# Twenty-two expert steps of image 0 inside image 1's scan, and a reordered middle

### What does this kernel compute?

```python
x = conv_block(x)                          # windowed attention and a GELU MLP, 128 channels, 32x32
t = to_tokens(x)                           # 1024 tokens an image
t = t + mamba_both_ways(ln(t))             # two directions:
#   xs, z = split(xn @ in_w.T);  xs = silu(conv4(xs));  dt, B, C = split(xs @ x_proj.T)
#   dt = softplus(dt @ dt_w.T + b);  dA = exp(dt*A);  dBu = dt*B*xs
#   h[t] = dA[t]*h[t-1] + dBu[t];  y = sum_s(h*C) + xs*D;  out = (y*silu(z)) @ out_w.T
xm = ln(t)                                 # experts:
probs = softmax(xm @ gate_w + gate_b);  cw = keep_top2(probs)
for e in range(8):                         # dense: every expert on every token
    acc += cw[:, e] * (gelu(xm @ W1[e] + b1[e]) @ W2[e] + b2[e])
t = t + acc
```

### What was edited?

The steps of image 0's experts in image 1's scan go from 16 to 22: steps 15, 17, ... 27 of the scan hold two, the others to 29 one. The 10 steps left are spread over the output stages. In the middle, conv 0 of image 1 is moved ahead of image 0's second norm, and image 0's logits and gate rows are moved behind image 1's convolved 1 and softplus. The DMAs that doubled the first chunks of dt and u become three copies on ScalarE, and two on VectorE with one on GpSimd. In the halved steps that open a new sum of states, the second half of that sum is issued one step later. GpSimd makes products in image 0's scan from step 17 on instead of 15.

```diff
-THIRDS_AT, POOL_FROM = 10, 15
-E_SCAN, E_SLAG = 15, 2
+THIRDS_AT, POOL_FROM = 10, 17
+E_SCAN, E_IN, E_SLAGS = 15, 22, (2, 3)
-E_BESIDE = 2, 2, 2, 4, 2
+E_BESIDE = 2, 2, 2, 2, 2
...
-    between = [("ln3 centered", 1), ("ln3 rstd", 1), ("out_proj", 0), ("ln5 centered", 0), ("ln5 rstd", 0),
-               ("project 0", 1), ("logits", 0), ("gates 0", 1), ("gates 1", 1), ("gate rows", 0), ("conv 0", 1)]
+    between = [("ln3 centered", 1), ("ln3 rstd", 1), ("out_proj", 0), ("project 0", 1), ("ln5 centered", 0), ("conv 0", 1),
+               ("ln5 rstd", 0), ("gates 0", 1), ("gates 1", 1)]
     order += [(st, img, 0) for st, img in between]
     order += [("project 1", 1, 0), ("conv 1", 1, 0)]
     for st in LAST:
         order += [(st, 1, 0)]
+        if st == "convolved 1":
+            order += [("logits", 0, 0)]
+        if st == "softplus":
+            order += [("gate rows", 0, 0)]
...
+def e_steps(img, k):
+    if img == 0 or k < E_SCAN:
+        return range(0)
+    at = [min(E_IN, (3 * (j - E_SCAN) + 1) // 2) for j in (k, k + 1)]
+    return range(*at)
...
             for img in range(IMAGES):
                 bc_store(img, 0)
                 c_load(img, 0)
-                double_first(sp, img, 0)
-                double_second(sp, img, 0)
                 bc_store(img, 1)
-                sp.wait_ge(dup[1], signal(dup[1], img, DUPS))
                 c_load(img, 1)
                 ...
                 if img == 0:
                     weights(0, range(NW))
...
             def scan(img, k):                                   # TensorE
+                parted = [j for j in (k - 1, k - 2) if halved(img, j) and at_step(j)[2] == 0]
                 if halved(img, k) and k < STEPS:
                     spread_half(img, k, 1)
-                if in_scan(img, k):
-                    hidden(0, k - E_SCAN)
+                if k - 2 in parted:
+                    sum_states(img, k - 2, (1,))
+                for i in e_steps(img, k):
+                    hidden(0, i)
                 ...
                 if k >= 1:
-                    sum_states(img, k - 1)
-                if in_scan(img, k - E_SLAG):
-                    summed(0, k - E_SLAG - E_SCAN)
+                    sum_states(img, k - 1, (0,) if k - 1 in parted else range(HALVES))
+                for hf, lag in enumerate(E_SLAGS):
+                    for i in e_steps(img, k - lag):
+                        if i // EHALF == hf:
+                            summed(0, i)
...
             def scan_begins(img, k):                            # ScalarE
-                double_first(act, img, 1)
-                double_second(act, img, 1)
+                low, high = slice(0, CG), slice(CG, 2 * CG)
+                act.wait_ge(dt_ready, signal(dt_ready, img, HALVES))
+                act.activation(dt[0][low, 1, :], dt[0][high, 0, :], ACT.Copy).then_inc(dt_copied, 1)
+                act.activation(dt[0][high, 1, :], dt[0][high, 0, :], ACT.Copy).then_inc(dt_copied, 1)
+                act.wait_ge(dt_copied, signal(dt_copied, img, 2))
+                act.wait_ge(u_ready, signal(u_ready, img, HALVES))
+                act.activation(dt[0][high, 0, :], dt[0][low, 0, :], ACT.Copy).then_inc(dt_copied, 1)
                 act.wait_ge(a_done, 1)
                 decays(img, 0)
...
+            def u_copies(img, k):                               # VectorE
+                low, high = slice(0, CG), slice(CG, 2 * CG)
+                dve.wait_ge(u_ready, signal(u_ready, img, HALVES))
+                dve.tensor_copy(u[0][low, 1, :], u[0][high, 0, :]).then_inc(u_copied, 1)
+                dve.wait_ge(u_copied, signal(u_copied, img, 2))
+                dve.tensor_copy(u[0][high, 0, :], u[0][low, 0, :]).then_inc(u_copied, 1)
...
+            def u_copies(img, k):                               # GpSimd
+                high = slice(CG, 2 * CG)
+                pool.wait_ge(u_ready, signal(u_ready, img, HALVES))
+                pool.tensor_copy(u[0][high, 1, :], u[0][high, 0, :]).then_inc(u_copied, 1)
+                pool.wait_ge(u_copied, signal(u_copied, img, 3))
```

More of the change, by code:

```diff
@@ L80 @@
 PRE = ["project 0", "gates 0", "conv 0", "project 1", "conv 1",
-       "convolved 0", "gates 1", "x_proj 0", "dt 0", "convolved 1", "softplus", "x_proj 1", "dt 1", "scan begins"]
-LAST = ["convolved 0", "x_proj 0", "dt 0", "convolved 1", "softplus", "x_proj 1", "dt 1", "scan begins"]
+       "convolved 0", "gates 1", "x_proj 0", "dt 0", "convolved 1", "softplus", "x_proj 1", "u copies", "dt 1", "scan begins"]
+LAST = ["convolved 0", "x_proj 0", "dt 0", "convolved 1", "softplus", "x_proj 1", "u copies", "dt 1", "scan begins"]
 IN_ORDER = ["project 0", "gates 0", "project 1", "gates 1"], ["project 0", "gates 0", "gates 1", "project 1"]
@@ L116, in schedule @@
         order += [(st, 1, 0)]
+        if st == "convolved 1":
+            order += [("logits", 0, 0)]
+        if st == "softplus":
+            order += [("gate rows", 0, 0)]
     order += [("scan", 1, k) for k in range(STEPS + 1)]
-    i = EHALF
+    i = E_IN
     for st, steps in zip(POST, E_BESIDE):
-        order += [(st, 1, 0)] + experts(0, range(i, i + steps), begin=EHALF)
+        order += [(st, 1, 0)] + experts(0, range(i, i + steps), begin=E_IN)
         i += steps
-    order += experts(0, range(i, HSTEPS + LAG), begin=EHALF)
+    order += experts(0, range(i, HSTEPS + LAG), begin=E_IN)
     order += experts(1, range(HSTEPS + LAG))
@@ L176, in dve_products @@
     return SPP * spreads(img, k) - pool_products(img, k)
-def in_scan(img, k):
-    return img == 1 and E_SCAN <= k < E_SCAN + EHALF
+def e_steps(img, k):
[3 more added lines that the diff above has]
+    return range(*at)
 def at_chunk(k):
@@ L353, in expert_bank @@
         def expert_bank(img, i):
-            return 1 + i % 4 if img else H_BANKS[i % 2] if i < EHALF else 4 + (i - EHALF) % 3
+            return 1 + i % 4 if img else H_BANKS[i % 2] if i < E_IN else (6, 4, 7)[(i - E_IN) % 3]
         def sum_bank(img, i):
-            return S_BANK if img == 0 and i < EHALF else ACC[i // EHALF]
+            return ACC[i // EHALF] if img else S_BANK
         def hx(img, i):
-            return (hx_scan if img == 0 and i < EHALF else hx_late)[i % NX]
+            return (hx_scan if img == 0 and i < E_IN else hx_late)[i % NX]
         cw_dram = nc.dram_tensor("cw_dram", [IMAGES, EXPERTS, N], F32, kind="Internal").ap()
@@ L404, in build @@
         DUPS = 3 * 16
-        dup = [sem(f"dup_{hf}", DIRS * BLK * DUPS) for hf in range(HALVES)]
+        dup = [sem(f"dup_{hf}", (DIRS * BLK - 1) * DUPS) for hf in range(HALVES)]
+        dt_copied, u_copied = sem("dt_copied", 3), sem("u_copied", 3)
         bc_stored = sem("bc_stored", 16 * DIRS)
@@ L451, in double_first @@
             cols = slice(HALF * hf, HALF * hf + HALF)
-            before = DUPS * (BLK * d + b)
-            if img or d or b:
+            before = DUPS * (BLK * d + b - 1)
+            if img or before:
                 queue.wait_ge(dup[hf], signal(dup[hf], img, before))
@@ L463, in double_second @@
             cols = slice(HALF * hf, HALF * hf + HALF)
-            queue.wait_ge(dup[hf], signal(dup[hf], img, DUPS * (BLK * d + b) + 32))
+            queue.wait_ge(dup[hf], signal(dup[hf], img, DUPS * (BLK * d + b - 1) + 32))
             own = dt_u[d][:, :, 2 * b, cols]
@@ L552, in _ @@
                         double_first(sp, img, c)
-                    if in_scan(img, k) and (k - E_SCAN) % EBLK == 0 and k - E_SCAN >= EBLK:
-                        weights(0, [NW - 1 + (k - E_SCAN) // EBLK])
+                    for i in e_steps(img, k):
+                        if i % EBLK == EBLK - 1:
+                            weights(0, [NW + i // EBLK])
                 if img == 0:
                     weights(0, range(NW))
-            weights(0, range(NW + EXPERTS - 1, EXPERTS * HALVES))
+            weights(0, range(NW + E_IN // EBLK, EXPERTS * HALVES))
             weights(1, range(NW - 1))
@@ L784, in stage @@
                         if d == 0 and img:
-                            pe.wait_ge(cwt_ready, signal(cwt_ready, img))
+                            pe.wait_ge(xm_ready, signal(xm_ready, img))
                             if c == 3:
@@ L794, in stage @@
                             pe.wait_ge(sp_raw, signal(sp_raw, img, CHUNKS))
+                            if img:
+                                pe.wait_ge(cwt_ready, signal(cwt_ready, img))
                         pe.matmul(ps[:, dt_bank(img, d, c), :], dt_t[96:96 + RANK, d, b, :], half(dtr[d], hf)[96:96 + RANK, :],
@@ L830, in spread, with open_sum @@
                 mm.then_inc(b_psum, 1)
-            def open_sum(img, k):
+            def open_sum(img, k, halves):
                 d, b, _ = at_step(k)
@@ L839, in open_sum, with sum_states @@
                     pe.wait_ge(yz_ready, signal(yz_ready, img, k // PAIRS_S))
-                for hf in range(HALVES):
+                for hf in halves:
```

(46 more changed lines are left out.)

### What did one profiled run look like?

One profiled execution on the slowest core, in us unless ns is written; L12 is line 12 of the kernel. 1 busy time (PEld: TensorE's weight loads), 2 busy tenths in 40 slices (PEclk: granted clock), 3 DMA queues, 4 the chain that ended last, 5 costly groups with the idle time before them and its releaser, 6 DMA issues.

```text
span 806.4 us, 6248 instructions; the slowest of 8 cores (801.9 to 806.4 us)
## 1 busy us (share of the span) xinstructions
PE 581.7 (72%) x1944; PEld 210.2 (26%) x1944; DVE 613.7 (76%) x587; ACT 410.7 (51%) x517; POOL 473.5 (59%) x270
## 2 busy tenths in 40 slices
PE   5956999926665565556794755665778777799998
PEld 2833443301111111111241211111122221244443
DVE  2498315979999889999539899999889989722443
ACT  4243647858464223242362595652667868063432
POOL 1693001218999979999400269999788868436000
PEclk9888999967786568697897856576688989999999
DMA  8000000143522775545003434424743433113532
GB/s 252 3 1 1 1 1 0 33 111 96 138 79 71 173 175 130 130 123 138 1 0 41 112 80 100 117 77 98 173 106 91 102 71 90 52 30 66 101 69 63
DMA packets 26706, 66.41 MB, mean 82 GB/s; under 512 B 3954, under 2 KB 5250, under 8 KB 26674
## 3 DMA queue, kind: packets, MB, share of 16 engines
q1 hardware_dynamic: 24370, 59.73, 30.8%
q10 hardware_dynamic: 2304, 6.29, 3.4%
HBM read 51.78 MB, written 1.64 MB: 66 GB/s over the span
## 4 chain that ended last, share of the span: by engine, by line
PE 21%; POOL 11%; issue 11%; DVE 10%; DMA 3%; ACT 1%; SPq 1%; ACTq 0%; POOLq 0%; DVEq 0%
POOL arena L1710 7%; PE ps L939 6%; PE ps L927 5%; DVE arena L1463 3%; PE ps L854 2%; DMA arena<-bc_dram 2%; DVE ps L1451 2%; PE ps L881 2%; DVE arena L1481 2%; DMA arena<-arena 2%; PE ps L775 1%; DVE arena L1380 1%; POOL arena L1684 1%; POOL arena L1691 1%; POOL arena L1682 1%
## 5 line engine op out<-in xcount | busy, mean ns | idle before, releaser
L1710 POOL TENSOR_TENSOR arena<-arena 128x1024 f32<-128x1024 f32 x126 | 293.9, 2353 | 80.5 <-DVE arena L1481 44.7
L854 PE MATMUL ps<-arena,sum_w 128*64 128x512 f32 x512 | 182.8, 854 | 79.7 <-POOL arena L1710 78.3
L1481 DVE TENSOR_TENSOR_SCAN arena<-arena,ps 128x1024 f32<-128x1024 f32 x85 | 189.8, 2269 | 0.6
L1169 ACT ACTIVATE arena<-arena,a_neg 128x1024 f32<-128x1024 f32 x119 | 132.9, 1142 | 103.5 <-DMA arena<-arena 44.4
L1435 DVE TENSOR_TENSOR ps<-arena,ps 128x1024 f32<-128x1024 f32 x85 | 99.6, 1212 | 8.1 <-DMA arena<-arena 8.1
L854 PEld LDWEIGHTS ps<-arena,sum_w 128*64 128x64 f32 x512 | 42.3, 180 | 178.8 <-POOL arena L1710 111.7
L1222 ACT ACTIVATE arena<-ps,vec 128x512 f32<-128x512 f32 x64 | 43.9, 688 | 85.5 <-PE ps L927 85.4
L828 PE MATMUL ps<-parts,sel_bc 96*64 96x512 bf16 x188 | 39.7, 513 | 66.0 <-DVE ps L1435 65.9
L1463 DVE TENSOR_TENSOR_SCAN arena<-arena,ps 128x512 f32<-128x512 f32 x68 | 80.9, 1228 | 0.0
L939 PE MATMUL ps<-arena,w 128*128 128x512 f32 x128 | 69.0, 629 | 0.0
L927 PE MATMUL ps<-x_in,w 128*128 128x512 f32 x128 | 68.9, 627 | 0.0
(11 more groups left out here) (166 smaller groups left out, 871.0 us busy)
## 6 DMA issues: line engine op xcount, KB each, us to landing
arena<-bc_dram SPq DMA_DIRECT2D x128, 256.0 KB, 4.3
arena<-arena SPq DMA_DIRECT2D x42, 256.0 KB, 3.9
w_head<-cw_dram SPq DMA_DIRECT2D x32, 256.0 KB, 4.6
x_in<-bc_dram ACTq DMA_DIRECT2D x18, 256.0 KB, 4.5
arena<-arena ACTq DMA_DIRECT2D x6, 256.0 KB, 3.1
x_in<-in_x SPq DMA_DIRECT2D x2, 512.0 KB, 6.6
w<-in_W SPq DMA_DIRECT2D x1, 1024.0 KB
out<-y SPq DMA_DIRECT2D x4, 256.0 KB, 3.8
```

The source lines that it names most:

```text
L854: mm = pe.matmul(ps[CG * i:CG * i + CG, Y_BANK + hf, :], sum_w[:], half(hb[:, unit(k, i) % NHB, :], hf), start=False, stop=(pr == PAIRS_S ...
L1169: act.activation(u_banks(i) if pool_makes(img, k, i) else da[:, unit(k, i) % NDA, :], dt[d][:, SPP * b + i, :], ACT.Exp, scale=a_neg[:, d, ...
L1481: dve.tensor_tensor_scan(hb[:, n % NHB, :], decay, drive, 0.0, ALU.mult, ALU.add).then_inc(h_scanned, 1)
L1710: pool.tensor_tensor(hb[:, n % NHB, :], hb[:, n % NHB, :], cb[:, k % NC, :], ALU.mult).then_inc(hc_ready, 1)
```

### What were the times without the change?

| what | value |
|---|---|
| time, median of 3 runs | 806.99 us (806.41 to 809.99) |
| the profiled execution's own time | 808.42 us |
| its span on the slowest core (core 5) | 806.4 us |
| PE, DVE, ACT, POOL busy | 581.7, 613.7, 410.7, 473.5 us |
| granted TensorE clock, mean, core 5 | 0.822 |
| 400 to 465 us | the middle, ending with image 1's first product |
| 464.8 to 700 us | image 1's scan |
| 700 to 806 us | image 1's output stages and all experts that are left |

### What was expected?

TensorE was taken to bound the tail and VectorE image 1's scan. Gains of 9.5 us (tail), 2 us (middle) and 1 us (image 0), less 1.5 us (scan), made 11 us, so 796 us; range 787 to 805 us.

### Did it help?

Run time went down by 1.2%.

The median is 798.91 us beside 806.70 us for the kernel before on the same chip, 7.8 us less. One of the four runs of the changed kernel was in the chip's slower state (815.93 us), and the ratio is of the fast runs alone: 0.9883, with a 95% interval of 0.9861 to 0.9905, so about 9.4 us of 806.7 are gained (1.17%), and between 7.7 and 11.2 us by the interval. The profiled execution took 798.78 us, with a span of 797.1 us on its slowest core, core 1. PE, DVE, ACT and POOL were busy for 579.2, 617.6, 414.7 and 473.6 us: almost the same work in a shorter span.

The account below looks back on a forecast made before the run.

Parts of the forecast that it names:

- the middle: Between image 0's second norm sum and image 1's first scan: reordering and copies were to gain 2 us.
- the tail: From 700 us, limited by TensorE: six expert steps of 1.72 us leave, 10.3 us, of which 9.5 us are gained.
- the scan of image 1: VectorE's halved scan at 7.1 us a step: 3 us lost to late spreads, 1.5 us taken back, net loss 1.5 us.
- image 0: Image 0's part: copies give 2 us, the product returned to VectorE takes 1.2 us, counted as 1 us gained.
- bubble: In the tail: about 1 us allowed in case image 1's gate chain is not fully hidden behind the ten remaining steps.
- spreads that come late: In image 1's scan: a spread may come late behind double expert steps, as TensorE nears VectorE's period; 3 us lost.
- the parted sums: In image 1's scan: sums parted at the two block boundaries were to give back 1.5 us.
- the copies: Replace DMAs: in the middle they remove a chain with 4.02 us VectorE idle, costing some 2 us; image 0 gains 2 us.
- The product that went back to VectorE: In image 0: a product returned to VectorE was to cost 1.2 us.

### Why was the prediction right about the direction and wrong about the middle?

The forecast was 796 us, between 787 and 805 us; the measured median is 798.91 us. The main cause of the 9.4 us is the one forecast first: six expert steps left a tail in which TensorE is the limit and went into a scan in which VectorE is. With this move alone undone the kernel took 0.9971 of the time before instead of 0.9883, so the move is worth 0.88 points, 7.1 us, give or take 2.5 us by the two intervals, and the tail was 106.8 us long again instead of 99.6 us. That the sum came so near is in part luck. The tail gave 2.3 us less than its term and the middle 2.8 us less, the scan of image 1 gave 2.6 us more and image 0 0.8 us more, so that misses of 5.1 and 3.4 us mostly cancelled.

*The tail: right mechanism, bubble too small.* Six steps at 1.72 us were put at 10.3 us, less a bubble of 1 us. The stage shrank by 7.2 us (7.4 us on the mean of eight cores). The six steps and one pair of matmuls that reads the gate rows of image 0 (1.1 us) left it, and TensorE now stands idle for 4.27 us ahead of image 1's gate rows: 11.4 less 4.3 us make 7.1 of the 7.2 us. Two steps of 1.72 us beside that gate had gone, and they had covered it: with four there the kernel before waited 0 to 0.7 us. The matmuls behind the hole are slow for a while, with a granted clock of 0.62 from 727.0 to 729.4 us, 0.53 to 731.1 us, and 1.00 again from there on; full clock is 2.4 GHz, so a part of these 4 us ran at the lower level of 1.2 GHz. The Trainium skill, in "TensorE: Matmul & The Clock Gate", section "What's actually happening", says that the throttled state is the default one and that activity releases it; this trace agrees in the release, with 1.94 us for the first two hidden matmuls after the pause and 1.02 us for the two behind them. This dip is no further price of the hole, though: the kernel before had one as large (0.53 from 722.4 to 726.0 us, two pairs of matmuls of 2.02 and 1.85 us) while TensorE worked without a gap, so the two tails lose about 1.8 us each by it. Placing four steps beside the gate and none behind it did not win the hole back on the slowest core: it gave 1.08 us of waiting at the gate rows and 3.16 us at the first weighting, and the kernel took 0.9905 of the time before. With ten steps left, the tail's middle is there as long as the chain of gate, gate-row store, weight rows and first weighting. A part of that chain is VectorE held up by GpSimd, in the changed kernel's tail:

```profile
722.03 0.69 DVE L1594 TENSOR_TENSOR arena<-arena 128x512 f32<-128x512 f32 x1
722.17 1.67 POOL L1777 TENSOR_TENSOR arena<-arena,w_head 128x512 f32<-128x512 f32 x1 [2.02 <-ACT arena L1247]
722.75 1.63 DVE L1595 TENSOR_TENSOR arena<-arena,tri 128x512 f32<-128x512 f32 x1
724.01 1.50 POOL L1777 TENSOR_TENSOR arena<-arena,w_head 128x512 f32<-128x512 f32 x1 [0.17 <-POOL arena L1777]
724.42 1.64 DVE L1596 TENSOR_TENSOR arena<-arena 128x512 f32<-128x512 f32 x1
```

A gate step of 0.69 us took 1.63 and 1.64 us while GpSimd weighted (1.67 and 1.50 us instead of 1.27), which made the gate 1.9 us longer; the gate of the kernel before had one such step, of 1.64 us. The Trainium skill, "SBUF — State Buffer", section "Who interferes with whom", says that a VectorE instruction with two SBUF inputs contends with a GpSimd instruction that reads SBUF; the rows above agree. No run took the overlap away.

*The scan: the double steps cost less than forecast, if anything.* 3 us were put down for spreads that come late behind a second expert step, and 1.5 us taken back for the parted sums: a loss of 1.5 us. The scan went from 232.5 to 231.4 us instead, and with one step each again it was 232.6 us. These are the slowest cores; the means of eight are 231.7, 231.2 and 229.6 us, by which the double steps would cost 1.6 us and the rest of the change give back 2.1 us; with one step each the cores lay between 226.5 and 232.7 us, so neither figure is settled. On both readings the net is a gain of 0.5 to 1.1 us. That GpSimd, at 6.6 us a step on average, stays under VectorE's 7.1 us held: it had 6.7 us of idle time left from 600 to 680 us. TensorE's busy time in that scan stayed at 163 us (162.5 before) with 12 more expert matmuls of each kind, at a granted clock of 0.80 instead of 0.77; the clock differs as much between profiles of kernels with the same 22 steps (0.77 to 0.82), so how much of this is the change's doing is open. How much the parted sums gave was not tried by itself.

*The middle: the step that failed.* The forecast was a gain of 2 us; the stage became 0.8 us longer (0.0 on the mean of eight cores). The forecast named what did it, that image 0's weight rows would now stand late in the queue ahead of image 1's B and C rows, but gave it no price. It cost 4.65 us of waiting at the first scan on the slowest core, and 5.6 us on the mean of eight. With the weight rows issued behind those stores, the same kernel took 0.9817 of the time before, beside 0.9888 for the changed kernel on the same chip: 5.7 us, and the middle fell to 57.5 us. Two delays make up the price, and no run parted them. SyncE's program waits for the gate rows, so the first B and C store went out at 457.24 us instead of 429.21 us. Behind the 0.75 MB it then needed 3.72 us to land, while in the kernel before, with an empty queue, the wait for it ended 2.0 us after its issue (444.93 to 446.94 us on SyncE). The Trainium skill, "DMA: Bandwidth & Descriptors", section "Queues, rings and completion order", says that each DMA engine consumes the descriptors of a ring in order; the longer landing agrees. The gate did come back between conv 1 and softplus as forecast (439.29 us instead of 414.20 us), but what the reorder and the copies give was put too low: with the queue free the stage is 5.7 us shorter than before, not 2. By the stage's length 3.3 us of that are the reorder's (60.8 us with the old order, 57.5 us with the new one and a free queue; 2.7 us on the mean of eight cores) and 2.4 us the copies' (63.2 to 60.8 us with the old order; 3.0 us on the mean). By the kernels' times the reorder's share is not settled: the old order took 0.9861 of the time before (0.9833 to 0.9889), the new one with the free queue 0.9832 (0.9784 to 0.9881).

*Image 0: 1 us forecast, 1.8 us seen.* The copies shortened the way from the end of the products that make u to the first scan from 10.2 us (164.98 to 175.17 us) to 7.8 us (166.47 to 174.27 us). The product that went back to VectorE was put at 1.2 us of loss; the scan of image 0, from first scan to last gating, took 217.97 us before and 217.05 us after, so no loss is seen (216.6 and 216.5 us on the mean of eight cores). The two profiles are of different cores, and before that way they differ by 1.5 us the other way; on the mean of eight the second norm sum comes 2.8 us earlier, nearly all of it ahead of the scan. No run isolated this term.

### What carries over to other kernels?

Work moved from a stage where an engine is the limit into one where that engine has room is paid in full only while the rest of the old stage still hides its longest dependent chain; count what stays against that chain and not only what leaves. When a reorder makes a producer later, look at every queue whose program order puts its consumer ahead of something else: the wait then lands on the transfer behind it, which had nothing to do with the reorder. A wait that is filled in one place must be looked for again one link further down the chain.

### What did the runs show of the hardware that was not expected?

With seven scan steps of two expert steps each, TensorE's busy time in the 560 to 700 us stretch rose only from 105.0 to 110.8 us, as the summing matmuls of the experts became shorter (664 ns instead of 731 from 600 to 680 us) and the granted clock there was 0.89 instead of 0.85. And a dip of the granted clock in the tail, of some 4 us, did not need a pause of TensorE. On the changed kernel's slowest core the dip came behind the pause of 4.27 us, and the 16 small matmuls that turn the gate rows took 2.31 us. In the kernel before and with one expert step a scan step there was no pause, and these 16 took 1.49 us; but there the clock fell earlier, to 0.53 from 722.4 to 726.0 us and to 0.62 from 719.5 to 724.0 us, right behind the 16 matmuls of eight columns that make the logits, with TensorE busy throughout. On five of the eight cores of the kernel before the clock stayed at 1.00 throughout the tail. What decides is not shown.
